# Attention plus mixture of experts: attention outputs in column groups, projection in row groups of 32, and three weight chunks split on another engine

**Profile.** How to read it: one execution, slowest core, us unless ns; L and a number is a source line. 1 busy time by engine, 2 the same in 40 slices (tenths; PEclk the granted TensorE clock), 3 DMA queues, 4 the chain that set the end, 5 groups by cost and what they waited for, 6 DMA issues and landing times.

```text
span 141.6 us, 2399 instructions; the slowest of 8 cores (140.7 to 141.6 us)
## 1 busy us (share of the span) xinstructions
PE 132.2 (93%) x901; PEld 117.0 (83%) x901; DVE 87.2 (62%) x204; ACT 71.0 (50%) x125; POOL 27.1 (19%) x33
## 2 busy tenths in 40 slices
PE   6999999999999589999999999999999999999920
PEld 6878788887987589888998899989998999899920
DVE  3025478599999896753676522869745454545491
ACT  5043698998951644567735444444444434343100
POOL 7100036990999000000000000004000000000040
PEclk9999999999999999999999999999999999999998
DMA  7699999400498980000000859940400000000004
GB/s 98 226 263 298 321 332 332 157 5 2 109 326 258 265 238 0 0 0 5 0 0 9 231 238 271 295 154 0 150 5 0 0 0 0 0 7 0 0 0 148
DMA packets 6363, 16.80 MB, mean 119 GB/s; under 512 B 816, under 2 KB 1840, under 8 KB 6352
## 3 DMA queue, kind: packets, MB, share of 16 engines
q1 hardware_dynamic: 6352, 16.65, 38.3%
HBM read 15.53 MB, written 1.11 MB: 118 GB/s over the span
## 4 chain that ended last, share of the span: by engine, by line
PE 76%; DVE 17%; issue 3%; ACT 1%; DVEq 0%; ACTq 0%
PE up_ps L760 26%; PE m L778 17%; PE acc L778 13%; PE up_ps L567 4%; DVE h_gelu L1061 3%; DVE h_lo L1052 3%; DVE dn_lo L906 3%; PE up_ps L573 2%; DVE ln_stats L923 2%; PE acc L682 2%; PE acc L674 1%; PE m L730 1%; DVE x_tok L944 1%; PE m L703 1%; PE m L586 1%
## 5 line engine op out<-in xcount | busy, mean ns | idle before, releaser
L1052 DVE TENSOR_TENSOR h_lo<-h_gelu,h_hi 128x512 fp32r<-128x512 f32 x36 | 24.7, 690 | 20.3 <-ACT h_hi L477 20.2
L477 ACT ACTIVATE h_hi<-h_gelu 128x512 fp32r<-128x512 f32 x36 | 22.5, 630 | 27.4 <-DVE h_gelu L1061 20.7
L1061 DVE TENSOR_TENSOR h_gelu<-h_gelu,gates 128x512 f32<-128x512 f32 x32 | 25.2, 791 | 13.3 <-ACT h_gelu L466 13.3
L466 ACT ACTIVATE h_gelu<-up_ps 128x512 f32<-128x512 f32 x36 | 21.2, 592 | 20.4 <-PE up_ps L760 18.1
L760 PE MATMUL up_ps<-x1t_hi,up_hi 128*128 128x512 f32 x72 | 28.7, 399 | 0.0
L760 PE MATMUL up_ps<-x1t_hi,up_lo 128*128 128x512 f32 x72 | 28.4, 395 | 0.0
L357 POOL TENSOR_TENSOR ln_rstd<-ln_var_eps,mhalf 128x2 f32<-128x2 f32 (+1 forms) x9 | 6.8, 772 | 108.7 <-DVE ln_var_eps L933 108.7
L778 PE MATMUL acc<-dn_hi,h_hi 128*128 128x256 f32 x72 | 20.6, 286 | 2.1 <-DVE h_lo L1052 2.1
L760 PE MATMUL up_ps<-x1t_lo,up_hi 128*128 128x512 f32 x72 | 22.3, 391 | 0.0
L778 PE MATMUL m<-dn_hi,h_lo 128*128 128x256 f32 x72 | 20.4, 283 | 0.0
L778 PE MATMUL m<-dn_lo,h_hi 128*128 128x256 f32 x72 | 20.4, 283 | 0.0
(11 more groups left out here) (144 smaller groups left out, 169.9 us busy)
## 6 DMA issues: line engine op xcount, KB each, us to landing
gates<-gate_dram SPq DMA_DIRECT2D x16, 512.0 KB, 7.0
gates<-up_t SPq DMA_DIRECT2D x5, 384.0 KB, 13.1
gates<-down_t SPq DMA_DIRECT2D x5, 384.0 KB, 14.3
x_t<-xt SPq DMA_DIRECT2D x4, 256.0 KB, 6.3
x_tok<-xt_prefix SPq DMA_DIRECT2D x2, 512.0 KB, 7.5
out<-out_tok SPq DMA_DIRECT2D x3, 256.0 KB, 2.5
h_gelu<-up_t SPq DMA_DIRECT2D x1, 384.0 KB, 9.0
h_gelu<-down_t SPq DMA_DIRECT2D x1, 384.0 KB, 9.9
```

The source lines that it names most:

```text
L466: act.activation(h_gelu[:, (NE * t + u) % NHG, :], up_ps[u % NUP][:, :], ACT.Gelu).then_inc(gelu_done, 1)
L477: act.activation(h_hi[:, u % RING, :], h_gelu[:, g % NHG, :], ACT.Copy).then_inc(hi_done, 1)
L1052: dve.tensor_tensor(h_lo[:, u % RING, :], h_gelu[:, (NE * t + u) % NHG, :], h_hi[:, u % RING, :].bitcast(F32), ALU.subtract).then_inc(lo_d ...
L1061: dve.tensor_tensor(held, held, gates[:, r, :], ALU.mult)\
```

**Starting point.**

| what | value |
| --- | --- |
| median of 3 runs | 143.71 us (143.59 to 147.9) |
| the profiled execution's own time | 143.37 us |
| its span on the slowest core (the eight: 140.7 to 141.6) | 141.6 us |
| TensorE (PE) busy | 132.2 us, 93% of the span |
| VectorE (DVE) busy | 87.2 us, 62% |
| ScalarE (ACT) busy | 71.0 us, 50% |
| GpSimd (POOL) busy | 27.1 us, 19% |
| share of the chain that ended last: PE, DVE, issue, ACT | 76%, 17%, 3%, 1% |
| granted TensorE clock, mean of each core | 0.987 to 0.995 |

**Computes.**

```python
qkv = ids @ qkv_w.T + qkv_b
q, k, v = jnp.split(qkv, 3, axis=-1)                 # 16 wide each
wei = jnp.where(tril, jnp.einsum('btd,bsd->bts', q, k), 0.0)
out = jnp.tile(jnp.einsum('bts,bsd->btd', wei, v), (1, 1, 16))
x = _layernorm(ids + out @ proj_w.T + proj_b)
shared = einsum('tse,she->th', gelu(einsum('th,seh->tse', x, shared_up)), shared_down)
probs = softmax(x @ router_w.T);  topk_p, topk_i = top_k(probs, 4)
gate = zeros_like(probs).at[..., topk_i].add(topk_p)
act = gelu(einsum('th,reh->tre', x, routed_up)) * gate[:, :, None]
routed = einsum('tre,rhe->th', act, routed_down)
x = _layernorm(shared + routed)                      # shapes (4, 2048, 256); experts 128 wide
```

**Patch.** Three things change together.

1. Attention outputs. Before, the values and the state were stored four times side by side, so that one matmul of 128 columns made four copies of the output of a chunk, [128, 512] for a tile. Now they are stored once, 32 columns wide, and the matmul of chunk c goes to output partitions 32c to 32c+31: the output of a tile is [128, 128], with a chunk in each group of 32 partitions. The split of the output into `o_hi` and `o_lo` is one operation each for a tile.
2. Projection. Before, the three products lay stacked in the 128 rows of one matmul of each chunk (four of 128 rows in a tile). Now a chunk's product has 32 rows, those of its group, and there are three products: twelve matmuls of 32 rows in a tile, and each chunk's result has a PSUM bank of its own. Signals for the projection are given once in a tile and no longer for each half.
3. Order and engines. GpSimd makes the low halves of chunks 0 (both), 1 (down) and 2 (both); VectorE makes the rest: chunk 1 (up), 3, 4 and 5 (before: 1 up, 2 down, 3 down, 4 down). GpSimd waits with chunk 2 for the end of the router. On VectorE only the statistics of one chunk stand between the two halves of the router of tile 0, where two chunks' statistics, moments and variance stood. The transpose and the copy of the gates stand one step earlier on TensorE and ScalarE. One more filler matmul (`keep`) goes behind the projection of tile 0.

```diff
-        att = [(m0, m1, up_ps[1], m2, acc[0], acc[1]), (up_ps[2], acc[1], up_ps[0], up_ps[0], acc[0], acc[1])]
+        att = [(m0, m1, up_ps[1], m2, acc[1]), (up_ps[2], acc[1], up_ps[2], up_ps[2], acc[1])]
-        proj_at = (((m0, 0), (m0, 1), (m2, 0), (acc[0], 0)), ((m0, 0), (m0, 1), (m2, 0), (m2, 1)))
+        proj_at = (((m0, 0), (acc[0], 0), (m2, 0), (up_ps[0], 0)), ((m0, 0), (acc[0], 0), (m2, 0), (acc[1], 0)))
+        heads_at = [slice(c * QD, (c + 1) * QD) for c in range(NCH)]
-        BY_DVE = ((1, 0), (2, 1), (3, 1), (4, 1))
+        BY_POOL = ((0, 0), (0, 1), (1, 1), (2, 0), (2, 1))
 # gpsimd
             for a, b in PAIRS:
                 rstd(ln1, 0, a, b)
-            for c, k in parts[:4]:
+            for c, k in BY_POOL[:3]:
                 split_low(c, k)
-            for a, b in PAIRS:
-                rstd(ln1, 1, a, b)
-            for c, k in parts[4:]:
-                split_low(c, k)
+            pool.wait_ge(gate_done, 1)
+            split_low(*BY_POOL[3])
+            rstd(ln1, 1, 0, NCH)
+            split_low(*BY_POOL[4])
 # scalar
-            def front_o(p, i):
-                cols = slice(2 * i * P, 2 * (i + 1) * P)
-                act.wait_ge(ot_ps, 2 * p + i + 1)
-                act.activation(o_st[:, cols], att[p][OUTS + i][:, cols], ACT.Copy).then_inc(ohi_done, 1)
+            def front_o(p):
+                act.wait_ge(ot_ps, p + 1)
+                act.activation(o_hi[:, :], att[p][OUT][:, 0:P], ACT.Copy).then_inc(ohi_done, 1)
             high(0, 0)
+            front_gate(0)
             high(0, 1)
             gelu(0, 2)
-            front_gate(0)
             split(3, 0)
 # tensor
-                for c in (2 * i, 2 * i + 1):
-                    pe.matmul(att[p][OUTS + i][:, tokens[c]], v4[:, p, c].rearrange("p k j -> p (k j)"), scores[:, c, :],
-                              start=c % 2 == 0, stop=False)
+                for c in range(NCH):
+                    pe.matmul(att[p][OUT][heads_at[c], 0:P], v_tok[:, p, c, :], scores[:, c, :], start=True, stop=False)
-                for c in (2 * i, 2 * i + 1):
-                    mm = pe.matmul(att[p][OUTS + i][:, tokens[c]], state[:, c].rearrange("p k j -> p (k j)"), q_t[:, tokens[c]],
-                                   start=False, stop=c % 2 == 1)
+                for c in range(NCH):
+                    mm = pe.matmul(att[p][OUT][heads_at[c], 0:P], state[:, c, :], q_t[:, tokens[c]], start=False, stop=True)
-                for c in (2 * i, 2 * i + 1):
-                    last = c == NCH - 1 or proj_at[p][c][0] is not proj_at[p][c + 1][0]
-                    mm = pe.matmul(projected(p, c), o_st[:, tokens[c]], w_st[:, :], start=False, stop=last)
+                for n, (o, w) in enumerate(((o_hi, w_hi), (o_hi, w_lo), (o_lo, w_hi))):
+                    for c in range(NCH):
+                        mm = pe.matmul(projected(p, c), o[heads_at[c], :], w[heads_at[c], :], start=False, stop=n == 2)
                 up(0, 1)
                 up(0, 2)
+                front_gatet(0)
                 up(0, 3)
-                front_gatet(0)
             residual(0, (0, 1))
-            for i in range(2):
-                front_across(0, i)
-            residual(0, (2,))
+            front_across(0)
+            residual(0, (2, 3))
             front_qkv(1)
-            front_proj(0, 0)
-            residual(0, (3,))
-            front_proj(0, 1)
-            keep(5, up_ps[0])
+            front_proj(0)
+            keep(6, up_ps[1])
 # vector
                     if t == 0:
+                        if u in (9, 10):
+                            split_low(5, u - 9)
-            for k in (1, 3):
-                lo_part(w_st, wst_ps_bank[:, C:2 * C], k * QD, (k + 1) * QD).then_inc(wst_split, 1)
-            for i in range(2):
-                front_o(0, i)
+            dve.tensor_tensor(w_lo[:, :], wst_ps_bank[:, C:2 * C], w_hi[:, :].bitcast(F32), ALU.subtract).then_inc(wst_split, 1)
+            front_o(0)
             split_low(1, 0)
             router_shift(0)
-            front_moments(1, 0)
+            dve.wait_ge(proj_ps, 2)
+            stats(ln1, 0, 1, lambda c: projected(1, c))
             router_gate(0)
+            stats(ln1, 1, NCH, lambda c: projected(1, c))
+            moments(ln1, 1, 0, NCH)
+            var_eps(ln1, 1, 0, NCH)
             low(0, 0)
             low(0, 1)
-            front_moments(1, 1)
-            split_low(2, 1)
-            for i in range(2):
-                front_x1(1, i)
-            split_low(3, 1)
-            split_low(4, 1)
+            normalise(ln1, 1, 0, NCH, lambda c: projected(1, c), x1_tok[:, 1])
+            for c in range(3, 5):
+                for k in range(2):
+                    split_low(c, k)
```

More of the change, by code:

```diff
@@ L100, in build @@
         b_kvq, b_pre, follows = (kvq_sb[:, KH * QKV + i:KH * QKV + i + 1] for i in range(3))
-        w_st = sb("w_st", [P, C], F32R)
+        w_hi, w_lo = (sb(n, [P, C], F32R) for n in ("w_hi", "w_lo"))
         lg_t = sb("lg_t", [LG, T])
         q_t, kv_t = sb("q_t", [HS + 1, T]), sb("kv_t", [KV, T])
-        k_tok, v4 = sb("k_tok", [P, NCH, HS]), sb("v4", [P, NT, NCH, NQ, QD])
+        k_tok, v_tok = sb("k_tok", [P, NCH, HS]), sb("v_tok", [P, NT, NCH, QD])
         scores = sb("scores", [P, NCH, P])
@@ L115, in build @@
         before = sb("before", [HS, HS])
-        state = sb("state", [HS + 1, NCH, NQ, QD])
-        o_st = sb("o_st", [P, T], F32R)
+        state = sb("state", [HS + 1, NCH, QD])
+        o_hi, o_lo = (sb(n, [P, P], F32R) for n in ("o_hi", "o_lo"))
         rt_st = sb("rt_st", [P, KH, P], F32R)
@@ L131, in build @@
         bearer = sb("bearer", [P, 1])
+        loaded = sb("loaded", [P, 1])
         gate_t = sb("gate_t", [NRT, T])
@@ L152, in build @@
         FIRST_CONSTS, CONSTS = 3, 11
-        consts, v4_zeros = sem("consts"), sem("v4_zeros")
+        consts, v_zeros = sem("consts"), sem("v_zeros")
         pre_kv_ps, pre_kv_t_done, pre_tok_ps = sem("pre_kv_ps"), sem("pre_kv_t_done"), sem("pre_tok_ps")
@@ L233, in total @@
             return pre_ln[:, c, :]
-        att = [(m0, m1, up_ps[1], m2, acc[0], acc[1]), (up_ps[2], acc[1], up_ps[0], up_ps[0], acc[0], acc[1])]
-        QKV_PS, SCORES, TOKENS, STATES, OUTS = 0, 1, 2, 3, 4
+        att = [(m0, m1, up_ps[1], m2, acc[1]), (up_ps[2], acc[1], up_ps[2], up_ps[2], acc[1])]
+        QKV_PS, SCORES, TOKENS, STATES, OUT = 0, 1, 2, 3, 4
         pre_ps = (up_ps[0], up_ps[2])
@@ L331, in _ @@
                                base=0, pattern=[[-1, P]], channel_multiplier=1).then_inc(consts, 1)
-            for buf in (rt_st[:, :, :], state[:, :, :, :]):
+            for buf in (rt_st[:, :, :], state[:, :, :]):
                 zero(buf).then_inc(consts, 1)
@@ L339, in _ @@
                                base=0, pattern=[[1, P]], channel_multiplier=-1).then_inc(consts, 1)
[L341 to L344, removed]
+            pool.affine_select(out=state[:, :, :], in_=state[:, :, :], compare_op=ALU.not_equal, fill=1.0,
+                               base=-HS * (QD + 1), pattern=[[0, NCH], [1, QD]], channel_multiplier=QD).then_inc(consts, 1)
             zero(h_hi[:, RING - 1, :]).then_inc(still, 1)
@@ L358, in rstd @@
                     .then_inc(ln.rstd_done, b - a)
-            parts = [(c, k) for c in range(NWC) for k in range(2) if (c, k) not in BY_DVE]
             for a, b in PAIRS:
                 rstd(ln1, 0, a, b)
-            for c, k in parts[:4]:
+            for c, k in BY_POOL[:3]:
                 split_low(c, k)
-            for a, b in PAIRS:
-                rstd(ln1, 1, a, b)
-            for c, k in parts[4:]:
-                split_low(c, k)
+            pool.wait_ge(gate_done, 1)
+            split_low(*BY_POOL[3])
+            rstd(ln1, 1, 0, NCH)
+            split_low(*BY_POOL[4])
             for a, b in PAIRS:
@@ L399, in front_tok @@
                 act.activation(k_tok[:, :, :], tokens_kv(att[p][TOKENS], 0), ACT.Copy).then_inc(tok_done, 1)
-                act.activation(v4[:, p, :, :, 0:HS], tokens_kv(att[p][TOKENS], 1).unsqueeze(2).to_broadcast([P, NCH, NQ, HS]),
-                               ACT.Copy).then_inc(tok_done, 1)
+                act.activation(v_tok[:, p, :, 0:HS], tokens_kv(att[p][TOKENS], 1), ACT.Copy).then_inc(tok_done, 1)
             def prefix_kv(i):
@@ L412, in front_state @@
                 ps = att[0][STATES][0:HS, 0:NST * HS].rearrange("p (c f) -> p c f", c=NST)
-                act.activation(state[0:HS, :, :, 0:HS], ps[:, 0:NCH, :].unsqueeze(2).to_broadcast([HS, NCH, NQ, HS]),
-                               ACT.Copy).then_inc(state_done, 1)
+                act.activation(state[0:HS, :, 0:HS], ps[:, 0:NCH, :], ACT.Copy).then_inc(state_done, 1)
                 act.activation(before[:, :], ps[:, NCH, :], ACT.Copy).then_inc(before_done, 1)
@@ L489, in tile @@
                             front_gate(1)
-            act.wait_ge(v4_zeros, 2)
```

(84 more changed lines are left out.)

10 lines of the change are left out of this document (3 added, 7 removed).

**Predicted.** TensorE's list was taken to bound the kernel: 1.6 + 1.0 + 2.1 - 0.5 - 0.3 = 3.9 us off 143.7, so 139.8 us, range 138.5 to 141.8; near 141.8 with serial row groups.

**Outcome.** Change in run time: -2.7%.

| | before | after |
| --- | --- | --- |
| median time | 143.65 us (4 runs) | 139.48 us (4 runs, 139.39 to 140.11) |
| ratio, 95% interval | | 0.9734 (0.9686 to 0.9783) |
| span of the profiled execution, slowest core (all eight) | 141.6 us (140.7 to 141.6) | 137.7 us (137.0 to 137.7) |
| busy: PE, DVE, ACT, POOL | 132.2, 87.2, 71.0, 27.1 us | 129.8, 82.7, 69.5, 18.7 us |
| chain that ended last: PE, DVE | 76%, 17% | 84%, 9% |

What follows compares the result with a forecast made beforehand.

Steps and rivals of the forecast that it cites:

- TensorE's list bounds the kernel, and only what lies ahead of the routed experts can be won: TensorE, busy almost without a gap: time is won only by shortening its list up to the first routed experts or ending waits there.
- Column groups take the two attention products from 2.2 to 0.6 us a tile: Attention products within and across chunks on TensorE: 2.2 to about 0.6 us a tile, saving 1.6 (tile 1) and 1 us (tile 0).
- Twelve matmuls of 32 rows cost as much as four of 128 if row groups overlap: Projection on TensorE: about the 0.73 us of four 128-row matmuls, overlap assumed; some 1 us more in each tile if not.
- ScalarE's copy gives back 0.5 us: ScalarE's copy of the transposed activations, until now hidden behind the attention products, should cost 0.5 us of the gain.
- The filler: Filler matmul on TensorE: counted as a cost of 0.3 us.
- Nothing else gives time back: The sum over the kernel: the only losses counted were 0.5 us for ScalarE's copy and 0.3 for the filler.
- The waits for low parts are worth 2.1 us, as the profile counts them: TensorE's waits for VectorE's low parts: 2.1 us in all, and TensorE can use no more of the earlier gates than that.
- The gates come earlier because GpSimd ends earlier and because the router stands ahead of the statistics: First gates on VectorE: several microseconds sooner, with GpSimd's work ended earlier and the router ahead of most of the statistics.
- The way to slower, four splits of 2 us or more each: VectorE's splits ahead of the first gate delay gates and TensorE; with serial row groups about 145.5 us; slower given 0.04.

**Why the prediction came out right, and where its steps missed.**

The main cause of the measured gain, from 143.65 to 139.48 us, is that TensorE no longer waits for the low parts of the first routed experts: 2.1 us of idle time before, none after. Two edits together brought that. The low halves that GpSimd made of chunks 3 to 5 went to VectorE, so that the two no longer subtract side by side while the first gates are due, and on VectorE the router went ahead of most of the statistics. To size them, take the stretch of TensorE from its first product of scores and values to its last matmul, which lasts 123.73 us in the kernel before and 120.01 after, 3.72 less (medians of the eight cores). On the kernel before, these two edits alone made it 2.83 us shorter, the same on every core to 0.08 us. The shorter attention and projection made it 0.77 us shorter alone, and 0.89 on top of the two.

On the kernel before, neither of the two edits does it alone. The new engines alone took 1.67 us off the stretch (2.83 on two cores, 1.10 to 1.93 on the six others, where gates read back late from DRAM held up a later low part), the new order around the router alone 0.59. Left out of the whole change, the engines cost 0.85 us and the router's order 1.40.

The forecast was 139.8 us, 3.9 us less: 1.6 and 1.0 us from the attention products of tile 1 and tile 0, 2.1 from the waits for low parts, less 0.5 for a copy and 0.3 for a filler. Step by step, with the starts of the same work in the two traces (core 2 before, core 7 after):

- *TensorE's list bounds the kernel, and only what lies ahead of the routed experts can be won.* Right. All 3.74 us between the two traces are there at 52 us, when the up product of expert 10 starts; from there to the last matmul TensorE takes 79.46 us in both.
- *Column groups take the two attention products from 2.2 to 0.6 us a tile.* Right in kind: eight passes took 0.42 us instead of 1.06 and 1.15. For tile 1 the stretch from the first of these products to the experts fell from 2.07 (22.77 to 24.84 us) to 0.73 us (22.11 to 22.84), 1.3 instead of the 1.6 us forecast, which had added up durations that overlap (1.06 and 1.15 us, where the starts lie 0.98 and 1.09 apart); the filler behind tile 0's projection began 1.07 us earlier, where 1.0 was forecast.
- *Twelve matmuls of 32 rows cost as much as four of 128 if row groups overlap.* It was assumed, and it holds: four start within 0.01 us, and the twelve take 0.55 us where the four took 0.57. The Trainium skill, TensorE: Matmul & The Clock Gate, Part 3 (The mechanism), says that tiles in different row groups overlap with starts some 4 ns apart; this trace agrees, with starts 0 to 0.01 us apart.
- *ScalarE's copy gives back 0.5 us.* The wait came elsewhere and smaller: 0.26 us for the copy of the logits, none for that of the transposed activations. The filler cost 0.27 us, as forecast (six take 1.59 us where five took 1.32).
- *Nothing else gives time back.* Missed: the sum had no term for it. The projection of tile 1 now occupies both banks in which the first down product accumulates, so that product waits for VectorE's norm: 0.47 us after, and the lead over the kernel before fell from 1.60 us to 0.98 there. Two kernels show how near that is to a loss: with the router's order put back the same wait was 1.86 us and the stretch 1.40 us longer; with the shorter front alone it was 1.76 us, and of the 2.00 us won ahead of the experts 0.77 were left.
- *The waits for low parts are worth 2.1 us, as the profile counts them.* The waits did end, but the term was too small: from the start of the first down product to the up product of expert 10 TensorE took 19.30 us before and 16.54 after, so 2.76 us. The profile counts idle time alone; behind each of the three waits the matmuls start 0.20 to 0.22 us apart at first instead of 0.12, and the overlap with the matmul before is lost. The three waits in TensorE's timeline before:

```profile
47.26 0.38 PE L778 MATMUL acc<-dn_hi,h_hi 128*128 128x256 f32 x1 [1.36 <-DVE h_lo L1052]
...
49.28 0.36 PE L778 MATMUL acc<-dn_hi,h_hi 128*128 128x256 f32 x1 [0.33 <-DVE h_lo L1052]
...
52.80 0.39 PE L778 MATMUL acc<-dn_hi,h_hi 128*128 128x256 f32 x1 [0.40 <-DVE h_lo L1052]
```

- *The gates come earlier because GpSimd ends earlier and because the router stands ahead of the statistics.* The gates did come earlier: the first two were read by VectorE from 38.74 us on, 42.04 before. The two reasons were named side by side; the runs part them. With the old front, moving the splits alone brought the first low part of a routed expert from 47.2 to 43.6 us, with a router that ended no earlier; but on six cores of eight a later one still came 0.6 to 1.3 us late for TensorE, and only the earlier router ended that too. The earlier router alone, which ended 1.5 us sooner, brought the first low part from 46.7 only to 46.1 us (on two cores that started at the same time), because three splits beside GpSimd took 7.62 us. In the whole change the router's order pays in another way: it lets the norm of tile 1 end in time for the new bank.
- *The way to slower, four splits of 2 us or more each.* It did not come: VectorE's four splits took 0.95 us each, since GpSimd's last one was over at 35.2 us, when the first of them began. The price was real: with the new order of the router alone, beside GpSimd, VectorE's three took 2.6 us each.

The total was met because misses cancelled, which is luck: 0.66 us too little for the waits, against 0.26 us too much for the column groups and 0.62 us at the norm that had not been seen. By the starts in the two traces, 1.07, 1.34 and 2.76 us were won, and 0.27 (filler), 0.14 (between the filler and the attention of tile 1), 0.40 (up to the up product of expert 5, the wait for the logits in it) and 0.62 us (at the norm) were lost: 3.74.

**What to carry to other kernels.**

When two engines share a stream of splits, look at what an operation takes beside the other engine and alone (here 2.6 against 0.95 us): giving the slower engine less work can shorten both rows, though the other gets more (VectorE busy 85.2 us instead of 87.2, GpSimd 19.3 instead of 27.1, with that edit alone). When a matmul is cut into row groups that each need a PSUM bank, list who writes those banks next, and until when the results are read: with the old order of the router the new wait was 1.86 us, of 2.00 us that the shorter front had won. Take several coupled changes apart in both directions, alone and left out: the engines gave 1.67 us alone and cost 0.85 when left out, the router's order 0.59 and 1.40. And compare all cores over a stretch that starts after their first delays: by the fastest core the engines alone looked enough, and on six of eight they were not.

**What was not expected of the hardware.**

How GpSimd and VectorE share subtractions and products of two SBUF operands depends on which of them started first, by a few hundredths of a microsecond. With the router's order alone changed, GpSimd's split started 0.05 to 0.07 us ahead of VectorE's first, on all eight cores, and VectorE's three splits took 2.6 us each. In the whole change with the engines put back, VectorE's first split started 0.02 to 0.04 us ahead of GpSimd's second, again on all eight. There VectorE's three splits took 0.95 us each, and GpSimd's one 5.54 to 5.57 us on six cores, where one takes 1.84 alone. One core of each:

```profile
36.41 1.85 POOL L351 TENSOR_TENSOR up_lo<-gates,up_hi 128x768 fp32r<-128x768 f32 x1
36.47 2.61 DVE L907 TENSOR_TENSOR dn_lo<-gates,dn_hi 128x768 fp32r<-128x768 f32 x1
```

```profile
35.00 0.95 DVE L889 TENSOR_TENSOR dn_lo<-gates,dn_hi 128x768 fp32r<-128x768 f32 x1
35.02 5.56 POOL L351 TENSOR_TENSOR up_lo<-gates,up_hi 128x768 fp32r<-128x768 f32 x1
```

The Trainium skill, SBUF — State Buffer, Summary: rules for kernel authors, says that when VectorE has two SBUF inputs while GpSimd reads SBUF, the second to issue blocks until the first is done. The traces agree in who waits. How long differs: GpSimd's split of 5.56 us was held through three splits and two gates of VectorE in a row, and on the two cores where VectorE paused before its gates it was over after 4.4 us; in the other run the two engines took turns. What decides between the two, no run here settles.
